# Context block on one core: loads and stores in units of one channel half by 4096 columns instead of two halves by 2048

**Profiler page.** How to read it: one execution, slowest core, us unless ns; L and a number is a source line. 1 busy time by engine, 2 the same in 40 slices (tenths; PEclk the granted TensorE clock), 3 DMA queues, 4 the chain that set the end, 5 groups by cost and what they waited for, 6 DMA issues and landing times.

```text
span 1291.0 us, 8284 instructions
## 1 busy us (share of the span) xinstructions
PE 1005.1 (78%) x2204; PEld 443.3 (34%) x2204; DVE 999.8 (77%) x1747; ACT 580.1 (45%) x785; POOL 646.8 (50%) x198
## 2 busy tenths in 40 slices
PE   9989787878778697786887778777788787878740
PEld 5434333324233343333333333332333333333320
DVE  6989887888679777887868787787777877878660
ACT  2355453535435354453544445444353543545441
POOL 0075653908438092470925619175290752908437
PEclk9989898998989989898988989989799887998875
DMA  9989999999999999999999999999999999999969
GB/s 360 419 328 402 426 425 421 426 421 427 424 427 427 427 426 427 428 422 425 427 426 428 426 427 428 426 427 427 428 426 426 427 426 424 416 425 425 425 277 405
DMA packets 76351, 537.69 MB, mean 416 GB/s; under 512 B 5136, under 2 KB 5392, under 8 KB 15888
## 3 DMA queue, kind: packets, MB, share of 16 engines
q1 hardware_dynamic: 75344, 536.89, 99.3%
q10 hardware_dynamic: 960, 0.26, 0.1%
HBM read 268.70 MB, written 268.44 MB: 416 GB/s over the span
## 4 chain that ended last, share of the span: by engine, by line
DMA 52%; DVE 23%; PE 10%; issue 7%; POOL 6%; ACT 1%; SPq 0%; POOLq 0%; DVEq 0%
DMA xs<-in_x_dram 26%; DMA out_dram<-xs 25%; PE logits L203 8%; DVE products L299 8%; DVE exps L299 6%; DVE logits L290 6%; POOL xs L179 6%; DVE xs L333 3%; PE mapped L214 2%; DVE products L314 0%; POOLq L55 0%; ACT exps L243 0%; ACT xs L255 0%; DVE context L326 0%; SPq L134 0%
## 5 line engine op out<-in xcount | busy, mean ns | idle before, releaser
L203 PE MATMUL logits<-xs,neg_w 128*128 128x512 f32 x2048 | 972.2, 635 | 127.5 <-DMA xs<-in_x_dram 127.5
L179 POOL TENSOR_SCALAR xs<-xs,context 128x1024 f32<-128x1024 f32 x192 | 646.2, 3383 | 635.3 <-DVE context L326 635.3
L203 PEld LDWEIGHTS logits<-xs,neg_w 128*128 128x128 f32 x2048 | 411.0, 204 | 675.9 <-issue 490.5
L243 ACT ACTIVATE exps<-logits,neg_max 128x1024 f32<-128x1024 f32 x256 | 285.0, 1113 | 583.3 <-DVE logits L290 583.3
L290 DVE TENSOR_SCALAR_CACHE_REDUCE logits<-logits,neg_b 128x1024 f32<-128x1024 f32 x256 | 329.7, 1288 | 211.8 <-PE logits L203 211.8
L255 ACT ACTIVATE xs<-xs,context 128x1024 f32<-128x1024 f32 x256 | 285.4, 1137 | 99.1 <-DVE context L326 99.1
L299 DVE SCALAR_TENSOR_TENSOR products<-xs,exps 128x1024 f32<-128x1024 f32 x256 | 318.3, 1243 | 0.6
L299 DVE SCALAR_TENSOR_TENSOR exps<-xs,exps 128x1024 f32<-128x1024 f32 x256 | 313.7, 1226 | 0.0
L214 PE MATMUL mapped<-pooled,w2T 128*128 128x1 f32 x128 | 29.4, 351 | 113.2 <-DVE products L314 113.2
L214 PEld LDWEIGHTS mapped<-pooled,w2T 128*128 128x128 f32 x128 | 28.5, 328 | 126.0 <-issue 126.0
L333 DVE TENSOR_SCALAR xs<-xs,context 128x1024 f32<-128x1024 f32 x64 | 70.0, 1154 | 0.6
(11 more groups left out here) (15 smaller groups left out, 13.4 us busy)
## 6 DMA issues: line engine op xcount, KB each, us to landing
out_dram<-xs SPq DMA_DIRECT2D x126, 2048.0 KB, 27.5
xs<-in_x_dram SPq DMA_DIRECT2D x110, 2048.0 KB, 24.5
xs<-in_x_dram SPq DMA_DIRECT2D x35, 1024.0 KB, 23.0
out_dram<-xs SPq DMA_DIRECT2D x4, 1024.0 KB, 4.8
xs<-in_x_dram SPq DMA_DIRECT2D x2, 512.0 KB, 5.0
xs<-in_L_conv_w_dram ACTq DMA_DIRECT2D x1, 256.0 KB, 10.5
neg_w<-in_L_conv_w_dram ACTq DMA_DIRECT2D x1, 1.0 KB, 4.3
neg_b<-in_L_conv_b_dram ACTq DMA_DIRECT2D x1, 0.5 KB, 6.7
```

Source lines behind the costliest of these rows:

```text
L179: nc.gpsimd.tensor_scalar(resident(n, k, 1), resident(n, k, 1), context[:, n % ROUND, 1:2], None, ALU.add).then_inc(second_half_added, 1)
L203: last = nc.tensor.matmul(logits[:, c % LOGIT_BUFS, b * BANK:(b + 1) * BANK], neg_w1[:, h:h + 1].to_broadcast([P, P]), resident(n, k, h, b ...
L243: nc.scalar.activation(exps[:, c % EXP_BUFS, :], logits[:, c % LOGIT_BUFS, :], ACT.Exp, bias=neg_max[:, n % ROUND, k:k + 1], scale=-1.0, a ...
```

**Starting point.**

- time, median of 3 runs: 1290.34 us (1289.5 to 1292.37)
- the profiled execution: 1292.81 us, span 1291.0 us
- bytes moved by DMA: 537.69 MB, 416 GB/s over the span
- busy: PE, DVE, POOL, ACT: 1005.1, 999.8, 646.8, 580.1 us
- chain that ended last: DMA 52%, DVE 23%, PE 10%, issue 7%, POOL 6%

**Task.**

```python
xf = x.reshape(n, c, h * w)
logits = jnp.einsum('ncs,c->ns', xf, w1) + b1
attn = jax.nn.softmax(logits, axis=-1)
pooled = jnp.einsum('ncs,ns->nc', xf, attn)
ctx = jnp.einsum('oc,nc->no', w2, pooled) + b2
return x + ctx[:, :, None, None]
```

**Modification.**

- A unit is one half by 4096 columns: still 2 MB and 13 slots, but 16 KB of each partition's row instead of two runs of 8 KB. Chunks stay at 1024 columns, so a chunk needs two units.
- The first 8192 columns of the first sample are loaded in six transfers of both halves. All later units are loaded whole, also the last ones of a sample; only those of the very last sample come in pieces of 2048 columns.
- The context is added 2048 columns at a time. VectorE still adds the first 4096 columns of the second half. ScalarE does two such adds before the next sample's exponentials (four after the first sample), then one after every second exponential.
- Of exps there are three buffers, and the products of the first half are written over the chunk's logits in PSUM instead of into a buffer in SBUF; TensorE therefore waits for the weighted sums of three chunks before, not for the exponentials.
- In the last sample a load follows its slot's store by one transfer instead of two.

```diff
--- before.py
+++ after.py
@@ -16,17 +16,16 @@
     BANK = 512
     CHUNK = 1024
     CHUNKS = H * W // CHUNK
-    GROUP = 2048
-    PER = GROUP // CHUNK
-    GROUPS = H * W // GROUP
-    TOTAL = SAMPLES * GROUPS
+    UNIT = 4096
+    PER = UNIT // CHUNK
+    UNITS = H * W // UNIT * HALVES
+    TOTAL = SAMPLES * UNITS
     SLOTS = 13
-    LOGIT_BUFS = 3
-    EXP_BUFS = 2
+    ADD = 2048
+    ADDS = H * W // ADD
+    URGENT = UNIT // ADD
+    BUFS = 3
     ROUND = 2
-    LEAD = 4
-    QUEUED = 2
-    URGENT = 4
     WARM_UPS = 12
     DONE = 16
     LAST = SAMPLES - 1
@@ -37,20 +36,31 @@
 
 
 
-    def load_in_pieces(j):
-        return j < PER or j % GROUPS == GROUPS - 1
-
-    def store_in_pieces(j):
-        return j == 0 or j == LAST * GROUPS
-
-    def turn(j):
-        return j // SLOTS + 1
-
-    def second_pieces(j):
-        return sum(1 for i in range(j % SLOTS, j + 1, SLOTS) if load_in_pieces(i))
-
-    def stores_signalled(j):
-        return DONE * sum(PER if store_in_pieces(i) else 1 for i in range(j % SLOTS, j + 1, SLOTS))
+    def unit(n, g, h):
+        return n * UNITS + g * HALVES + h
+
+
+    EARLY = [(0, BANK), (BANK, CHUNK), (CHUNK, ADD), (ADD, UNIT), (UNIT, UNIT + ADD), (UNIT + ADD, 2 * UNIT)]
+    EARLY_UNITS = 2 * HALVES
+
+    def load_in_pieces(u):
+        return u >= TOTAL - HALVES
+
+    def store_in_pieces(u):
+        return u // UNITS in (0, LAST) and u % UNITS < HALVES
+
+    def loads_signalled(u):
+        return DONE * sum(1 for i in range(u % SLOTS, u + 1, SLOTS) if i >= EARLY_UNITS)
+
+    def second_pieces(u):
+        return DONE * sum(1 for i in range(u % SLOTS, u + 1, SLOTS) if load_in_pieces(i))
+
+    def stores_signalled(u):
+        return DONE * sum(2 if store_in_pieces(i) else 1 for i in range(u % SLOTS, u + 1, SLOTS))
+
+
+    def queued(u):
+        return 1 if u >= TOTAL - UNITS else 2
 
     with ExitStack() as ctx:
         def sb(name, shape):
@@ -59,9 +69,8 @@
         def sem(name):
             return ctx.enter_context(nc.semaphore(name))
 
-        xs = sb("xs", [P, SLOTS, HALVES, GROUP])
-        exps = sb("exps", [P, EXP_BUFS, CHUNK])
-        products = sb("products", [P, CHUNK])
+        xs = sb("xs", [P, SLOTS, UNIT])
+        exps = sb("exps", [P, BUFS, CHUNK])
         neg_w1 = sb("neg_w1", [P, HALVES])
         neg_b1 = sb("neg_b1", [P, 1])
         b2_cols = sb("b2_cols", [P, HALVES])
...
@@ -115,57 +126,69 @@
         block = ctx.enter_context(nc.Block())
 
         def resident(n, k, h, lo=0, hi=CHUNK):
-            j = n * GROUPS + k // PER
             at = k % PER * CHUNK
-            return xs[:, j % SLOTS, h, at + lo:at + hi]
+            return xs[:, unit(n, k // PER, h) % SLOTS, at + lo:at + hi]
+
+        def to_add(n, q, h):
+            at = q * ADD % UNIT
+            return xs[:, unit(n, q * ADD // UNIT, h) % SLOTS, at:at + ADD]
 
         @block.sync
         def _(sp):
-            def load(j):
-                n, g = divmod(j, GROUPS)
-                s = j % SLOTS
-                if j == 0:
-                    sp.dma_start(xs[:, s, :, 0:BANK], x_v[:, n, :, 0:BANK]).then_inc(first_bank_loaded, DONE)
-                    sp.dma_start(xs[:, s, :, BANK:CHUNK], x_v[:, n, :, BANK:CHUNK]).then_inc(slot_loaded[s], DONE)
-                elif load_in_pieces(j):
-                    sp.dma_start(xs[:, s, :, 0:CHUNK],
-                                 x_v[:, n, :, g * GROUP:g * GROUP + CHUNK]).then_inc(slot_loaded[s], DONE)
+            def columns(u, lo, hi):
+                n, i = divmod(u, UNITS)
+                g, h = divmod(i, HALVES)
+                return n, h, slice(g * UNIT + lo, g * UNIT + hi)
+
+            def load_piece(u, lo, hi, landed):
+                sp.dma_start(xs[:, u % SLOTS, lo:hi], x_v[:, *columns(u, lo, hi)]).then_inc(landed[u % SLOTS], DONE)
+
+            def load(u):
+                if not load_in_pieces(u):
+                    load_piece(u, 0, UNIT, slot_loaded)
+                    return
+                load_piece(u, 0, ADD, slot_loaded)
+                if u % HALVES == HALVES - 1:
+                    for v in range(u + 1 - HALVES, u + 1):
+                        load_piece(v, ADD, UNIT, second_loaded)
+
+            def store_piece(u, lo, hi):
+                n, h, cols = columns(u, lo, hi)
+                q = cols.stop // ADD
+                if h == 0:
+                    sp.wait_ge(first_half_added, n * ADDS + q)
+                elif q <= URGENT:
+                    sp.wait_ge(urgent_half_added, n * URGENT + q)
                 else:
-                    sp.dma_start(xs[:, s], x_v[:, n, :, g * GROUP:(g + 1) * GROUP]).then_inc(slot_loaded[s], DONE)
-                if load_in_pieces(j):
-                    sp.dma_start(xs[:, s, :, CHUNK:GROUP],
-                                 x_v[:, n, :, g * GROUP + CHUNK:(g + 1) * GROUP]).then_inc(second_loaded[s], DONE)
-
-            def wait_added(n, k):
-                sp.wait_ge(first_half_added, n * CHUNKS + k + 1)
-                if k < URGENT:
-                    sp.wait_ge(urgent_half_added, n * URGENT + k + 1)
+                    sp.wait_ge(second_half_added, n * (ADDS - URGENT) + q - URGENT)
+                sp.dma_start(out_v[:, n, h, cols], xs[:, u % SLOTS, lo:hi]).then_inc(slot_stored[u % SLOTS], DONE)
+
+            def store(u):
+                if store_in_pieces(u):
+                    lo = u % HALVES * ADD
+                    for h in (1, 0):
+                        store_piece(u // HALVES * HALVES + h, lo, lo + ADD)
                 else:
-                    sp.wait_ge(second_half_added, n * (CHUNKS - URGENT) + k - URGENT + 1)
-
-            def store(j):
-                n, g = divmod(j, GROUPS)
-                s = j % SLOTS
-                if store_in_pieces(j):
-                    for k in range(PER):
-                        wait_added(n, g * PER + k)
-                        sp.dma_start(out_v[:, n, :, g * GROUP + k * CHUNK:g * GROUP + (k + 1) * CHUNK],
-                                     xs[:, s, :, k * CHUNK:(k + 1) * CHUNK]).then_inc(slot_stored[s], DONE)
-                else:
-                    wait_added(n, g * PER + PER - 1)
-                    sp.dma_start(out_v[:, n, :, g * GROUP:(g + 1) * GROUP], xs[:, s]).then_inc(slot_stored[s], DONE)
-
-            for j in range(SLOTS):
-                if j == SLOTS - 1:
+                    store_piece(u, 0, UNIT)
+
+            for i, (lo, hi) in enumerate(EARLY):
+                first, at = lo // UNIT * HALVES, lo // UNIT * UNIT
+                sp.dma_start(xs[:, first:first + HALVES, lo - at:hi - at],
+                             x_v[:, 0, :, lo:hi]).then_inc(early_loaded[i], DONE)
+            for u in range(EARLY_UNITS, SLOTS):
+                if u == SLOTS - 1:
                     sp.wait_ge(w2_transposed, HALVES * HALVES)
-                load(j)
-            for j in range(TOTAL):
-                store(j)
-                if QUEUED <= j < TOTAL - SLOTS + QUEUED:
-                    sp.wait_ge(slot_stored[(j - QUEUED) % SLOTS], stores_signalled(j - QUEUED))
-                    load(j - QUEUED + SLOTS)
-            for j in range(TOTAL - SLOTS, TOTAL):
-                sp.wait_ge(slot_stored[j % SLOTS], stores_signalled(j))
+                load(u)
+            following = SLOTS
+            for u in range(TOTAL):
+                store(u)
+                while following < TOTAL and following - SLOTS + queued(following) <= u:
+                    before = following - SLOTS
+                    sp.wait_ge(slot_stored[before % SLOTS], stores_signalled(before))
+                    load(following)
+                    following += 1
+            for u in range(TOTAL - SLOTS, TOTAL):
+                sp.wait_ge(slot_stored[u % SLOTS], stores_signalled(u))
 
         @block.gpsimd
         def _(pool):
@@ -175,8 +198,8 @@
                                     pattern=[[-1, P]], channel_multiplier=1).then_inc(identity_made, 1)
             for n in range(SAMPLES):
                 pool.wait_ge(context_ready, n + 1)
-                for k in range(URGENT, CHUNKS):
-                    nc.gpsimd.tensor_scalar(resident(n, k, 1), resident(n, k, 1), context[:, n % ROUND, 1:2], None,
+                for q in range(URGENT, ADDS):
+                    nc.gpsimd.tensor_scalar(to_add(n, q, 1), to_add(n, q, 1), context[:, n % ROUND, 1:2], None,
                                             ALU.add).then_inc(second_half_added, 1)
 
         @block.tensor
@@ -188,19 +211,28 @@
                         nc.tensor.transpose(transposed[:, ch, oh * P:(oh + 1) * P],
                                             w2_rows[:, oh, ch * P:(ch + 1) * P], identity).then_inc(w2_transposed, 1)
 
+            def wait_loaded(n, k, b):
+                if n == 0 and k < EARLY_UNITS // HALVES * PER:
+                    at = k * CHUNK + b * BANK
+                    for i, (lo, hi) in enumerate(EARLY):
+                        if lo == at:
+                            pe.wait_ge(early_loaded[i], DONE)
```

(74 more changed lines are left out.)

**Estimate beforehand.** The prediction took the kernel as bound by its transfers. It summed 14 us (holes) + 1 (start) - 3 (rows) = +12 us, less some 2 for easier supply in the second sample, to 1300 us, range 1274 to 1324.

**Effect.** Change in run time: +7.7%.

The changed kernel took 1391.41 us (median of 4 runs, 1388.17 to 1394.11) against 1291.36 us: ratio 1.0767, 95% interval 1.0748 to 1.0785. It is 100 us slower; 1300 us were forecast.

What follows compares the result with a forecast made beforehand.

Steps and rivals of the forecast that it cites:

- the wider adds: Before a sample's first store, two adds of 2048 columns take 4.3 us where two of 1024 took 2.1.
- The cover of a sample's end: Queued transfers bridging the wait for a sample's first store: some 12 us to spare before the change, used up after it.
- the hole: Queue running dry before a sample's first store: about 1 us at each of 14 boundaries, 14 us.
- Rows of 16 KB: Longer rows over the middle of the run, credited with at most 0.25%, a gain of 3 us.
- The start: Start-up hole, 284 GB/s over 15.5 us, stays; first adds of twice the length cost about 1 us.
- The last sample: Cover grows by a transfer (4.9 us) and the four chunks start 4.9 us later: no change.
- The strongest way to the other side: Four chunks at full clock, so the hole never opens, and longer rows lift the steady rate 1%: 1278 us; faster 0.39.
- the direction: Whole kernel slower by over 0.2%, given a chance of 0.49.

**Why the prediction was wrong, and where it was right.**

The change made the kernel 100 us slower (1291.36 to 1391.41 us), and two causes make up nearly all of it: GpSimd's adds of 2048 columns, which hold up VectorE (taking them out of the changed kernel gave 51 us, putting them into the kernel before cost 84), and a queue of transfers that runs dry at each sample's end (closing it gave a further 44 us).

1. *GpSimd's adds became twice as long, and VectorE waits for them.* This is the larger cause, and the prediction left it out: it took every duration that it did not name as unchanged, and priced the wider adds only on ScalarE and at the start. With GpSimd's adds put back to 1024 columns and nothing else, the changed kernel fell from 1391.4 to 1340.0 us; with only GpSimd's adds widened, the kernel before rose from 1292.0 to 1375.8 us. VectorE's first weighted sum of a chunk took 3.52 us while GpSimd was adding 2048 columns at a time and 1.26 us once it had finished, in the same sample; in the kernel before, beside adds of 1024 columns, it took 1243 ns in the mean of the run. VectorE's cycle of a chunk was thus locked to GpSimd's 5.8 us instead of its own 3.5. Only the sums beside a GpSimd add are long; the median over the run is 1265 ns. ScalarE's adds stand behind the exponentials, and these behind VectorE's minimum, so stores came late as well: in the middle of a sample no transfer was issued between 690.93 and 712.04 us, and from 706 to 726 us 347 GB/s were moved; with GpSimd's adds at 1024 columns the stretch between two sample ends moved 428. Undoing the width gave 51 us and adding it to the kernel before cost 84, and part of the difference is seen in VectorE's own first adds: the four of each sample in the kernel before went from 70.0 to 292.7 us of busy time, the two of the changed kernel stood at 122.7 us beside wide GpSimd adds and at 53.5 beside narrow ones. How the 100 us divide between the two causes depends on which is undone first: no run has wide GpSimd adds together with loads issued sooner.

   The Trainium skill's page "SBUF — State Buffer", section "Who interferes with whom", says that a VectorE instruction with two SBUF inputs contends with a GpSimd instruction that reads SBUF, and one with a single SBUF input outside the two-port modes does not. The trace agrees as to who waits: the sum reads two SBUF tensors and stretches, the minimum reads PSUM and stays at 1286 to 1288 ns. VectorE's own adds have a single SBUF input and stretched as well, from 1154 to 4634 ns in the kernel before with wide GpSimd adds; whether they run in a two-port mode no run here shows. The Trainium skill says on the same page, section "SBUF: two separate sides", that whichever of the two starts first has the ports for its whole instruction and the other is blocked. For VectorE's adds the trace agrees: in that run one lasted from 654.77 to 660.70 us, with 0.75 us of work, beside a GpSimd add from 654.15 to 660.15. For the sums it does not. In the changed kernel one sum ended at 683.5 us and the next one at 689.3, while the GpSimd adds beside them ended at 684.1 and 689.9: VectorE had done its 1.25 us of work 0.6 us before the add was over, so it was let through some 1.9 us before its end. The profile's spans of GpSimd are rough, but for the sums the measured 3.52 us decide, and not the length of the whole add.

2. *The cover of a sample's end was used up, as predicted, but the hole was sized at a third.* The prediction had the first store 29 us behind the landing of a sample's last pair of units; measured were 29.1 us in the changed kernel and 28.8 with GpSimd's adds at 1024 columns and each load issued one transfer sooner. It had some 12 us to spare before and none after, hence a hole of about 1 us at 14 boundaries. With GpSimd's adds at 1024 columns the remaining loss was 1340.0 - 1292.0 = 48 us, over 3 us for each of the 15 ends of samples. Two things were missed. The queue is dry sooner: loads landed 21.6 us after their issue and not 24.5, as the prediction took over from the kernel before. At one sample's end in that run the last load was issued at 618.50 us and so landed at about 640.1, and the next store was issued at 642.83, 2.7 us too late. (SyncE now issues two stores and two loads at a time and then waits for ScalarE's adds, which fits a shorter queue; no run isolates it.) And a hole costs more than its empty time: over the 15 us around one, the DMA engines were busy for 0.87 of the time and moved 310 GB/s, where 0.87 of 427 would be 371. That the hole is the cause is shown from both sides: with each load issued one transfer sooner (8 transfers of 4.9 us, 39 us, behind a sample's last load instead of 6, 29.5 us) the time fell to 1295.8 us, and with the last pair in pieces of 2048 columns, so that its chunks start 4.9 us sooner, to 1304.0 us. With the adds of ScalarE and VectorE at 1024 columns too it stayed at 1347.7 us.

3. *Products in PSUM* were not in the sum. In the kernel before they cost 5 us (1297.1 us).

4. *Rows of 16 KB* were credited with 3 us, 0.25%. With GpSimd's adds at 1024 columns and each load issued one transfer sooner, where nothing interrupts the queue, they moved 430 to 431 GB/s against 426 to 427 with rows of 8 KB, about 0.9%. No run changes the rows alone, so that the rows do this is likely and not shown. If they do, the sign was right and the size too small; in the changed kernel the holes hide it.

5. *The start* was to lose 1 us more. From 64.5 to 80 us the changed kernel moved 165 GB/s instead of 284, which is 15.5 x (284 - 165)/427 = 4.3 us. By 161 us it had moved 355 GB/s in the mean instead of 387, which is 12 us; with GpSimd's adds at 1024 columns 377, or 4 us.

6. *The last sample* was to change nothing. Over the last 100 us of each execution the kernel before moved 371 GB/s, the changed kernel 350 (5 us lost), and the one with GpSimd's adds at 1024 columns 401 (7 us gained). So an estimate of the loss between samples in that run is 48 + 7 - 4 = 51 us (7 gained at the end, 4 lost at the start).

7. The strongest way to the other side, a hole that never opens, did not come about in the changed kernel. It did with GpSimd's adds at 1024 columns and the loads issued one transfer sooner, and the time was then that of the kernel before (1295.8 us) and not 1278.

So the direction and one mechanism held. Two steps failed: the wait of VectorE for GpSimd's wider adds was put at nothing, without a reason, and measured 51 us; and the hole at a sample's end was put at 1 us and measured 3 (1340.0 to 1295.8, 44 us in all). Some 4 us are left for the rest. The direction was in part luck: it was forecast at 0.49, for the smaller of the two causes.

**What to carry to other kernels.**

Where GpSimd works beside VectorE, the length of one GpSimd instruction can be a price that VectorE pays. Before it is widened, compare it with VectorE's cycle: here 3.4 us fitted beside a cycle of 3.5, and 5.8 us did not. Where a queue must bridge a latency, count the transfers that are left behind the last landing and compare them with the latency; a unit that is loaded half by half moves its first use to the landing of its second half. The cheapest mend here was the order of issue: one transfer sooner gave back 44 us.

**What the runs showed of the hardware that was not expected.**

- The wide GpSimd add is cheap for GpSimd only. Alone, at the end of the last sample, an add of 128 by 1024 took 2.84 us and one of 128 by 2048 5.44, nearly twice as much. Beside VectorE's sums the narrow one took some 3.4 us and the wide one 5.81. With narrow adds it was GpSimd that waited, 0.6 us at each, and the sums kept their 1.24 us; with wide ones GpSimd waited 0.4 us at each of half as many (576.3 us in all instead of 646.2), and the sums beside it took 3.52 us.
- A queue that had run dry did not come back at its full rate at once. With GpSimd's adds at 1024 columns the DMA engines were busy all the time from 650 to 655 us and yet moved 318 GB/s:

```profile
640.00:645.00 5.00, 5.00 (x11) 2.10 (x10) 3.60 (x4) 2.91 (x3) 5.00 (x2) 0.88 0.62 262
645.00:650.00 5.00, 5.00 (x13) 2.09 (x11) 3.06 (x5) 2.77 (x5) 5.00 (x3) 1.00 0.98 351
650.00:655.00 5.00, 4.04 (x9) 1.44 (x8) 4.74 (x9) 2.63 (x3) 5.00 (x2) 1.00 1.00 318
655.00:660.00 5.00, 3.56 (x9) 1.68 (x10) 2.98 (x6) 3.10 (x3) 5.00 (x2) 1.00 0.98 416
```

  So a busy share of 1.00 is no sign of the full rate: in the kernel before with wide GpSimd adds the share from 161 to 1200 us was 1.00 too, and the DMA engines moved 403 GB/s instead of 426. Why the packets take longer there was not tried and stays open.
